# Banded attention in a fused block: probabilities transposed by TensorE, or scores computed a second time with keys on the partitions

## The chip, the cores and the metric

One core of a Trainium2 chip. The metric is the device time of one execution in microseconds; the kernel before was run three times (474.7, 474.78 and 477.93 us), and its time is their median, 474.78 us. The profile is of one more execution of 476.04 us.

## What is computed

A block of layers on x of 2 x 1024 tokens with 128 features. First comes banded attention on the layer-normed x, with 16 heads of 8 dimensions and a window of 64 tokens to either side:

```python
q = (x @ w_q.T + b_q).reshape(n, t_len, H, DH)      # k, v alike
pos = t_idx + r_idx - W                             # 129 keys for each query, W = 64
scores = jnp.einsum('nthd,ntwhd->nhtw', q, k[:, clip(pos)]) * scale
scores = jnp.where(valid, scores, -jnp.inf)         # pos outside the sequence
p = jax.nn.softmax(scores, axis=-1)
out = jnp.einsum('nhtw,ntwhd->nthd', p, v_win).reshape(n, t_len, d) @ w_o.T + b_o
```

Behind it stand, each with a residual, a mixture of 8 experts with top-1 routing, a selective state-space layer with a scan over the tokens, and the same mixture of experts again. The change touches the attention and the order of loads around it; the rest is as before.

## The kernel before

**First stage (0 to 37 us).** SP (the DMA queue) loads x in four chunks of 512 tokens, then seven weights and biases (L188 to L190), then constants for the masks. For each chunk VectorE makes the statistics, GpSimd the power (L330), ScalarE the centred x (L434); TensorE transposes it and ScalarE copies it to xT (L439). TensorE then projects q, k (L883) and v (L887) in f32. GpSimd has scaled w_q before (L340), behind a wait for all seven weights. q and k are split into three bf16 parts, high, middle and low: ScalarE makes part 0 (L456), VectorE the rest (L608), GpSimd part 1 (L362), VectorE part 2 (L618). Six products of parts stand for one f32 product (`TERMS`), so that one matmul over 6 x 8 rows makes the scores of a head. VectorE adds the bias to v (L610).

**Operand stacks.** SP stores each chunk's parts into two stacks in DRAM (L204, three DMAs for q and three for k, a part repeated as often as the six terms use it), shifts v by half a tile with two more DMAs (L207, L208), waits until all have landed, and loads for each tile of 128 tokens one q tile, two k tiles and one row of padding (L214 to L217). Tiles are double buffered: a load waits until the scores of the tile before the last are done.

**Attention loop (37 to 178 us).** 16 tiles, each of four units: two blocks of 64 queries (s) by two halves of the heads (c). A unit makes the scores of 8 heads against 192 keys (L899: 8 matmuls of 113 rows, mask rows included, 64 columns, 192 keys; two column halves of the array), the negated maxima on VectorE (L624), four exponentials on ScalarE with the maximum as bias (L463), six 128 x 128 transposes of the probabilities on TensorE (L905, L907), copies of them out of PSUM by VectorE (L647, 512 columns) and ScalarE (L477, 256 columns), and the product with v (L925: 12 f32 matmuls, 24 instructions, of 18 columns, in four strips of the array). v has a column of ones, so the sum comes with the product. For each tile GpSimd lays out v anew (L369, L373). The result is turned back (out_T L484, out_back L932) and divided by the sum (L634, L636) into `on`. TensorE's order is written by hand: scores of unit u+2, transposes of unit u, product of unit u-1.

**End of the stage.** TensorE transposes `on` in chunks (L979), multiplies by w_o (L990), and VectorE adds the result to x (L663). That addition waits for GpSimd's x + b_o (L396).

## Time and profile before

| what | us |
|---|---|
| median of three runs | 474.78 |
| the profiled execution | 476.04 |
| its span, first to last instruction | 474.2 |
| TensorE matmul busy | 363.2 (77%) |
| VectorE busy | 269.7 (57%) |
| ScalarE busy | 227.9 (48%) |
| GpSimd busy | 138.9 (29%) |
| granted TensorE clock, share of full speed | 0.846 |

Lines of the profile name the engine (PE is TensorE, PEld its weight load, DVE VectorE, ACT ScalarE, POOL GpSimd, SPq the DMA-issuing queue of SyncE), the line of the kernel and what is written from what. A time stands first for the start from the span's beginning and then for the duration. Idle time in brackets names who ended it. The chain is followed back from the last instruction: what each piece waited for.

### The profile page before, as it was taken

The numbers are of one execution on the slowest core, as the hardware profiler recorded it, in microseconds if no ns is written. First come the engines' busy times: TensorE is split into PE (matmuls) and PEld (weight loads), VectorE is DVE, ScalarE is ACT, GpSimd is POOL, SyncE is SP. The second block draws the span as 40 slices with busy tenths as digits, with TensorE's granted clock in tenths as the row PEclk, the third lists the DMA queues.
The fourth block names the chain that finished last, engine by engine and source line by source line (L and its number), as shares of the span: only waits on it lengthen the run. The fifth ranks groups of instructions, "written<-read, shape, count | busy, mean of one in ns | idle before, by whom it ended". The sixth has DMA issues, their size and how long they took to land.

```text
span 474.2 us, 10608 instructions
## 1 busy us (share of the span) xinstructions
PE 363.2 (77%) x4150; PEld 272.2 (57%) x4150; DVE 269.7 (57%) x688; ACT 227.9 (48%) x558; POOL 138.9 (29%) x239
## 2 busy tenths in 40 slices
PE   0757798599999956968899998068079698999960
PEld 0435576477777746855678776032077466777750
DVE  3485597488999967279906211333872897141112
ACT  2645698589999945421234441065543112344410
POOL 2544121112122142001660445360030026504460
PEclk9996899999999987565999999559655659999995
DMA  7799999988998977000114541600000001144416
GB/s 192 161 196 227 140 204 222 112 86 105 103 111 98 136 233 231 1 0 1 47 46 109 157 130 54 181 10 1 0 1 0 1 13 39 55 109 146 130 57 185
DMA packets 76909, 47.80 MB, mean 101 GB/s; under 512 B 44314, under 2 KB 72506, under 8 KB 76764
## 3 DMA queue, kind: packets, MB, share of 16 engines
q1 hardware_dynamic: 74508, 42.95, 47.0%
q0 software_dynamic: 2368, 4.41, 2.9%
q8 instruction: 21, 0.34, 0.3%
q14 instruction: 12, 0.10, 0.1%
HBM read 34.55 MB, written 16.35 MB: 107 GB/s over the span
## 4 chain that ended last, share of the span: by engine, by line
PE 42%; DVE 29%; DMA 12%; SPq 5%; issue 4%; ACT 4%; POOL 4%; POOLq 0%; DVEq 0%
PE psum L1080 7%; PE psum L1060 5%; DMA hidden<-in_padrow 5%; DVE ranking L744 5%; PE psum L905 5%; DVE ranking L742 4%; PE psum L899 3%; DVE pTa L647 3%; PE psum L925 3%; PE psum L1013 3%; PE psum L869 3%; DMA k_stack<-parts 2%; PE psum L1097 2%; PE psum L907 2%; PE psum L1004 2%
## 5 line engine op out<-in xcount | busy, mean ns | idle before, releaser
L463 ACT ACTIVATE pr<-psum,negm 128x192 f32<-128x192 f32 x256 | 86.9, 431 | 8.9 <-DVE negm L624 7.6
L624 DVE TENSOR_REDUCE negm<-psum 128x4 f32<-128x768 f32 x64 | 61.0, 955 | 21.0 <-PE psum L899 20.9
L410 POOL DMA_INDIRECT ex_out<-yg,number x42 | 39.4, 939 | 64.2 <-DVE yg L798 55.0
L405 POOL DMA_INDIRECT ex_in<-xn,slot_i x32 | 33.7, 1054 | 79.1 <-DVE slot_i L761 70.5
L510 ACT ACTIVATE hidden<-psum,b 128x512 f32<-128x512 f32 x32 | 22.0, 687 | 70.0 <-PE psum L1004 70.0
L647 DVE COPY pTa<-psum 128x512 f32<-128x512 f32 x64 | 43.8, 685 | 5.9 <-PE psum L907 4.1
L858 PE MATMUL psum<-ident,xn 128*128 128x128 f32 x64 | 16.4, 405 | 40.2 <-ACT xn L434 29.5
L899 PE MATMUL psum<-hidden,qt 113*64 113x192 bf16 x512 | 35.1, 263 | 15.2 <-DMA hidden<-in_padrow 13.2
L434 ACT ACTIVATE xn<-x,ln_shift,ln_rstd 128x128 f32<-128x128 f32 x64 | 26.3, 483 | 42.0 <-DVE ln_shift L591 41.9
L527 ACT ACTIVATE hidden<-psum,b 128x320 f32<-128x320 f32 x56 | 29.5, 527 | 34.6 <-PE psum L1060 34.0
L905 PE MATMUL psum<-ident,pr 128*128 128x128 f32 x256 | 43.0, 292 | 3.2 <-DVE pTa L647 2.7
L798 DVE TENSOR_TENSOR yg<-psum,b 128x128 f32<-128x128 f32 (+1 forms) x42 | 9.5, 281 | 58.4 <-PE psum L1080 58.4
L1080 PE MATMUL psum<-w,hidden 128*128 128x128 f32 (+1 forms) x336 | 42.6, 280 | 0.0
L1004 PE MATMUL psum<-xT,w 128*128 128x512 f32 x64 | 41.7, 739 | 0.8 <-DVE lg L706 0.8
L1013 PEld LDWEIGHTS psum<-w,hidden 128*128 128x128 f32 x256 | 34.3, 200 | 12.8 <-issue 12.6
L1080 PEld LDWEIGHTS psum<-w,hidden 128*128 128x128 f32 (+1 forms) x336 | 38.1, 173 | 3.0 <-issue 0.3
L369 POOL COPY va<-v 128x128 f32<-128x128 f32 x32 | 9.9, 310 | 95.9 <-PE psum L925 95.9
L477 ACT COPY pTb<-psum 128x256 f32<-128x256 f32 (+1 forms) x64 | 27.2, 426 | 20.2 <-PE psum L907 17.4
L858 PEld LDWEIGHTS psum<-ident,xn 128*128 128x128 f32 x64 | 11.3, 214 | 43.4 <-ACT xn L434 32.7
L905 PEld LDWEIGHTS psum<-ident,pr 128*128 128x128 f32 x256 | 28.9, 146 | 11.5 <-DVE pTa L647 5.8
L1013 PE MATMUL psum<-w,hidden 128*128 128x128 f32 x256 | 34.5, 284 | 0.0
L330 POOL TENSOR_TENSOR ln_rstd<-ln_var,ln_power 128x4 f32<-128x4 f32 x16 | 17.5, 1094 | 56.8 <-DVE ln_var L585 56.8
(159 smaller groups left out, 641.6 us busy)
## 6 DMA issues: line engine op xcount, KB each, us to landing
hidden<-k_stack SPq DMA_DIRECT2D x32, 288.0 KB
w<-in_W SPq DMA_DIRECT2D x32, 256.0 KB, 3.1
qt<-q_stack SPq DMA_DIRECT2D x16, 192.0 KB
ex_in<-in_empty SPq DMA_DIRECT2D x2, 1128.8 KB, 9.7
hidden<-ex_out SPq DMA_DIRECT2D x8, 256.0 KB, 3.8
xg<-ex_in SPq DMA_DIRECT2D x28, 64.5 KB, 2.4
hidden<-in_band_k SPq DMA_DIRECT2D x4, 384.0 KB
q_stack<-parts SPq DMA_DIRECT2D x4, 384.0 KB, 6.0
```

Source lines behind the costliest of these rows:

```text
L405: nc.gpsimd.indirect_dma_start(ex_in[f], bass.IndirectOffsetOnAxis(ap=slot_i[:, t:t + 1], axis=0), xn[:, t, :], None).then_inc(S["scattere ...
L410: nc.gpsimd.indirect_dma_start(ex_out[f], bass.IndirectOffsetOnAxis(ap=number[0:m, e, j:j + 1], axis=0), yg[0:m, e % 2, j, :], None).then_ ...
L463: ins = nc.scalar.activation(pr[:, b, h, KEYS * p:KEYS * (p + 1)], bank[2 * b + h][:, KEYS * p:KEYS * (p + 1)], ACT.Exp, bias=negm[:, b, j ...
L527: nc.scalar.activation(hT[:, e % 2, k, 0:CAP], bank[2 + k][:, 0:CAP], ACT.Relu, bias=b1[:, FC * e + k:FC * e + k + 1]).then_inc(S["r"], 1)
L624: V.tensor_reduce(negm[:, b, :].rearrange("p (h g) -> p h g", h=HALF), psum[:, 2 * b:2 * b + 2, 0:2 * KEYS].rearrange("p h (g k) -> p h g ...
L647: V.tensor_copy(pTa[:, j % 2].rearrange("p j q -> p (j q)"), bank[4]).then_inc(pta_ok, 1)
L858: ins = tr(bank[c % 2][:, P * t:P * (t + 1)], xn[:, TPC * c + t, 0:D], ident[:])
L899: ins = mm(bank[2 * b + h][Q * m:Q * (m + 1), KEYS * p:KEYS * (p + 1)], qt[:, i, head, Q * s:Q * (s + 1)], kt[0:BROWS, i, s, head, :], sta ...
L905: tr(bank[4][:, P * g:P * (g + 1)], pr[:, b, g // 2, 2 * P * (g % 2):2 * P * (g % 2) + P], ident[:])
L1004: mm(bank[4 + k % 2], w1[:, 0, P * k:P * (k + 1)], xcols(c), start=True, stop=True).then_inc(S["h0"], 1)
L1013: ins = mm(bank[6 + c % 2][:, D * t:D * (t + 1)], hT[:, c % 2, k, P * t:P * (t + 1)], w2[:, 0, D * k:D * (k + 1)], start=k == 0, stop=k == ...
L1080: ins = mm(bank[6 + b][0:m, D * j:D * (j + 1)], hT[:, b, k, at:at + m], w2[:, b, D * k:D * (k + 1)], start=k == 0, stop=k == FC - 1)
```

## The change

**Loads.** x and the weights are interleaved: x chunk 0, ident, w_q, b_q, x chunk 1, w_k, b_k, x chunk 2, w_v, two halves of b_v, x chunk 3. GpSimd's scaling waits for five of them, TensorE's v projection for the other three. The DRAM stacks go. Two stacks for all 2048 tokens stand in SBUF: row 64 r + 8 d + n holds, for half r of the heads, dimension d and term n, the 8 heads side by side. They are filled from `parts` by 12 DMAs a chunk, each from 128 partitions into every eighth one. The columns of w_q and w_k are ordered on the host so that partition 64 r + 8 d + j holds head j of the half.

**Maxima as a term.** Terms 6 and 7 of row d = 0 hold the negated maximum of a query in a high and a low bf16 part, with ones on the keys' side; the second scores then come out with the maximum subtracted and go straight through the exponential, with keys on the partitions as the product with v needs them. The maxima go GpSimd (split) to VectorE (32 x 32 transposes) to SP (four stores to a small DRAM stack, wait, two loads into the q stack), for each pair of blocks. The mask is a product of an identity with a band, in the same accumulation.

**The loop.** 32 blocks of 64 tokens, written out without a loop. Scores run 6 blocks ahead (`AHEAD`) of the transposed scores; the product with v runs two behind. V is laid out once (`vv`). delta, bt and ct of the state-space layer lie in the probabilities' buffer and are cleared when the last `on` is done. Some constants (w_out, A_log, b_in) come padded from the host, and 15 constants are loaded between the tiles' maxima.

```diff
 @block.sync
+            def spread(made, c, part):
+                sp.wait_ge(made, 2 * (c + 1))
+                for w, dst in enumerate((qs, ks)):
+                    for n, term in enumerate(TERMS):
+                        if term[w] == part:
+                            sp.dma_start(dst[n:P:DH, :, CH * c:CH * (c + 1)], parts[:, w, part, CH * c:CH * (c + 1)]).then_inc(stack_in[c], 16)
+            def chunk(c):
+                for part, made in enumerate((part0, part1, part2)):
+                    spread(made, c, part)
+            for c in range(NCH - 1):
+                chunk(c)
+            def maxima_rows(i):
+                b = i % 2
+                sp.wait_ge(mt_ok, i + 1)
+                for k in range(2):
+                    for m in range(2):
+                        at = P * i + Q * k
+                        sp.dma_start(m_stack[:, m, at:at + Q].rearrange("r (e t) -> e r t", e=2), mt[Q * m:Q * (m + 1), b, k, :]).then_inc(max_out[b], 16)
+                sp.wait_ge(max_out[b], 64 * (i // 2 + 1))
+                for r in range(HALF):
+                    sp.dma_start(qs[Q * r + NTERM:Q * r + NTERM + 2, :, P * i:P * (i + 1)],
+                                 m_stack[8 * r:8 * (r + 1), :, P * i:P * (i + 1)].rearrange("(w g) m t -> w (g m) t", w=2)).then_inc(max_in[i % 4], 16)
+            for i in range(NT):
+                maxima_rows(i)
+                if i == 1:
+                    chunk(NCH - 1)
+                if 6 <= i < 11:
+                    constants(3 * (i - 6), 3 * (i - 5))
 @block.gpsimd
+            step(nc.gpsimd.memset(vv[:].rearrange("p b c g w -> p (b c g w)"), 0.0))
             rstd(0, 0)
...
+            def maxima_parts(i):
...
+                nc.gpsimd.tensor_copy(part[:, :, :, 0, :], negm[:, b]).then_inc(mp_hi, 1)
+                pool.wait_ge(mp_hi, i + 1)
+                nc.gpsimd.tensor_tensor(part[:, :, :, 1, :], negm[:, b], part[:, :, :, 0, :], ALU.subtract).then_inc(mp_ok, 1)
+            for i in range(NT):
+                maxima_parts(i)
+            pool.wait_ge(on_ok, NT)
+            for z in (delta, bt, ct):
+                ins = nc.gpsimd.memset(z, 0.0)
+            step(ins)
             pool.wait_ge(consts, 16 * N_CONST)
 @block.scalar
+            def probs(b):
+                keys = window(b)
+                cols = slice(Q * (keys[0] - b + 1), Q * (keys[-1] - b + 2))
+                for c in range(2):
+                    u = 2 * b + c
+                    act.wait_ge(sT_done, u + 1)
+                    if c == 0 and b >= 4:
+                        act.wait_ge(pv_done, b - 2)
+                    for r in range(HALF):
+                        got = bank[4 + (2 * u + r) % 3][:, 0:2 * KEYS].rearrange("p (g k) -> p g k", g=2)
+                        nc.scalar.activation(prT[:, b % 4, c, 2 * r:2 * (r + 1), cols], got[:, :, cols], ACT.Exp).then_inc(exp_ok, 1)
 @block.vector
                 for w in range(2):
                     dve.wait_ge(part1, 2 * c + w + 1)
                     V.tensor_tensor(parts[:, w, 2, CH * c:CH * (c + 1)], rest[:, c % 2, w], parts[:, w, 1, CH * c:CH * (c + 1)], ALU.subtract).then_inc(part2, 1)
+                for m in range(2):
+                    half = slice(Q * m, Q * (m + 1))
+                    V.tensor_tensor(vv[half, blocks * c:blocks * (c + 1)].rearrange("p b c g w -> p b (c g) w")[:, :, :, VW * m:VW * m + DH],
...
+            for b in range(AHEAD):
+                for c in range(2):
+                    maxima(b, c)
+                if b % 2 == 0 and b >= 2:
+                    maxima_T(b // 2 - 1)
+            for t in range(NBLK + 3):
+                b = t + AHEAD
+                if b < NBLK:
+                    maxima(b, 0)
+                if b % 2 == 0 and b <= NBLK:
+                    maxima_T(b // 2 - 1)
+                if t >= 4 and t % 2 == 0:
+                    out_norm(t // 2 - 2)
+                if b < NBLK:
+                    maxima(b, 1)
 @block.tensor
+            def banded(out, b):
+                edges = [s for s in (0, 1) if 0 <= b + 2 * s - 1 < NBLK and (b + 2 * s - 1) // BPB == b // BPB]
+                for r in range(HALF):
+                    for m in range(2):
+                        to = out[r][Q * m:Q * (m + 1), 0:2 * KEYS].rearrange("p (g s k) -> p g s k", g=2, s=3)
+                        if len(edges) == 2:
+                            mm(to[:, :, 0:3:2, :], eye[Q * r:Q * (r + 1), :], band[Q * r:Q * (r + 1)], start=True, stop=False, skip_group_check=True)
...
+            def products(out, b, c, fixed, moving):
+                keys = window(b)
+                for p in range(2):
+                    for r in range(HALF):
                         for m in range(2):
+                            j, own = 4 * c + 2 * p + m, slice(Q * r, Q * (r + 1))
+                            at = KEYS * p + Q * (keys[0] - b + 1)
+                            ins = mm(out[r][Q * m:Q * (m + 1), at:at + Q * len(keys)], fixed[own, j, Q * b:Q * (b + 1)],
+                                     moving[own, j, Q * keys[0]:Q * (keys[-1] + 1)], start=False, stop=True, skip_group_check=True)
+                return ins
+            def scores(b, c):
+                u = 2 * b + c
+                if c == 0 and (b == 0 or (b + 1) % (CH // Q) == 0 and b + 1 < NBLK):
+                    pe.wait_ge(stack_in[(b + 1) // (CH // Q)], 16 * 2 * NTERM)
+                if u >= 2:
+                    pe.wait_ge(neg_ok, u - 1)
...
+                products(out, b, c, qs, ks).then_inc(s_done, 1)
+            def scores_T(b, c):
+                u = 2 * b + c
+                if c == 0 and (b == 0 or b % 2 == 1 and b + 1 < NBLK):
+                    i = (b + 1) // 2
+                    pe.wait_ge(max_in[i % 4], 32 * (i // 4 + 1))
+                if u >= 1:
+                    pe.wait_ge(exp_ok, 2 * u - 1)
...
+                products(out, b, c, ks, qs).then_inc(sT_done, 1)
+            def times_v(q):
+                keys = window(q)
+                if q % 2 == 0 and q >= 2:
+                    pe.wait_ge(on_ok, q // 2)
+                pe.wait_ge(exp_ok, 4 * (keys[-1] + 1))
...
             pe.wait_ge(rest1, 2 * NCH)
+            pe.wait_ge(v_ok, 2 * NCH)
+            for t in range(NBLK + 3):
+                for c in range(2):
+                    if t + AHEAD < NBLK:
+                        scores(t + AHEAD, c)
+                    if t < NBLK:
+                        scores_T(t, c)
+                    if c == 0 and t >= 4 and t % 2 == 0:
+                        out_back(t // 2 - 2)
+                if 2 <= t < NBLK + 2:
+                    times_v(t - 2)
```

## Rows read from the trace of the kernel before

**Rows 1.** Two stages: us; busy (count) of PE, PEld, DVE, ACT, POOL; clock; DMA; GB/s.

```profile
37.20:178.60 141.40, 122.68 (x2471) 92.86 (x2472) 111.86 (x160) 112.35 (x338) 31.07 (x111) 0.93 0.98 150
178.60:474.20 295.60, 224.62 (x1617) 169.50 (x1616) 137.82 (x464) 100.49 (x192) 91.09 (x87) 0.79 0.23 67
```

**Rows 2.** The chain that ended last, attention stretch: start, us, what.

```profile
29.09 7.96 DMA hidden<-in_padrow
45.60 9.60 DMA hidden<-in_padrow
85.63 7.04 DMA hidden<-in_padrow
...
107.29 0.45 PE psum L899 x8
107.74 0.59 PE psum L905 x4
108.32 0.22 PE psum L907 x2
108.54 0.46 PE psum L925 x24
```

**Rows 3.** Timeline of VectorE, the copy of one unit and of 32 units later.

```profile
101.17 0.68 DVE L647 COPY pTa<-psum 128x512 f32<-128x512 f32 x1
...
160.70 0.68 DVE L647 COPY pTa<-psum 128x512 f32<-128x512 f32 x1
```

**Rows 4.** Groups of instructions, 0 to 180 us: busy us, mean ns of one.

```profile
L463 ACT ACTIVATE pr<-psum,negm 128x192 f32<-128x192 f32 x256 | 86.9, 431 | 8.9 <-DVE negm L624 7.6
L624 DVE TENSOR_REDUCE negm<-psum 128x4 f32<-128x768 f32 x64 | 61.0, 955 | 21.0 <-PE psum L899 20.9
L647 DVE COPY pTa<-psum 128x512 f32<-128x512 f32 x64 | 43.8, 685 | 5.9 <-PE psum L907 4.1
L477 ACT COPY pTb<-psum 128x512 f32<-128x512 f32 x15 | 8.8, 585 | 12.9 <-PE psum L907 12.0
```

**Rows 5.** Timeline of the first stage: GpSimd, ScalarE, VectorE.

```profile
5.41 1.04 POOL L330 TENSOR_TENSOR ln_rstd<-ln_var,ln_power 128x4 f32<-128x4 f32 x1 [4.58 <-DVE ln_var L585]
9.62 0.56 POOL L340 TENSOR_SCALAR wq<-wq 128x128 f32<-128x128 f32 x1 [3.16 <-DMA bv<-in_b_v]
13.42 0.56 ACT L439 COPY xT<-psum 128x512 f32<-128x512 f32 x1
14.70 1.63 POOL L350 MEMSET va<- 128x1836 f32 x1
17.96 0.69 ACT L456 ACTIVATE parts<-psum,bk 128x512 bf16<-128x512 f32 x1 [0.84 <-PE psum L883]
32.64 0.68 DVE L610 TENSOR_TENSOR ranking<-psum,bv 128x512 f32<-128x512 f32 x1
```

**Rows 6.** Timeline of the DMA queue of SP, a chunk's first stores and one weight.

```profile
4.83 0.43 SPq L190 DMA_DIRECT2D bk<-in_b_k  x1
21.28 1.63 SPq L204 DMA_DIRECT2D q_stack<-parts  x3
```

**Rows 7.** One stretch in which only chunk 0's stores move: last columns DMA share, GB/s.

```profile
22.00:27.50 5.50, 4.08 (x20) 2.54 (x19) 3.47 (x6) 3.94 (x9) 1.23 (x2) 1.00 0.98 315
```

**Rows 8.** DMA issues: count, KB each, median us to landing.

```profile
bin_raw<-in_ssm_b_in SPq DMA_DIRECT2D x6, 0.1 KB, 1.8
v<-ranking SPq DMA_DIRECT2D x8, 128.0 KB, 5.8
```

**Rows 9.** Timeline around the end of the attention and of GpSimd's clearing.

```profile
40.20 0.94 POOL L384 MEMSET ct<- 48x1024 f32 x1
...
170.18 4.51 POOL L396 TENSOR_TENSOR x<-x,bo 128x2048 f32<-128x2048 f32 x1
178.25 0.29 DVE L636 TENSOR_TENSOR on<-pTb,rden 128x128 f32<-128x128 f32 x1
181.24 0.69 DVE L663 TENSOR_TENSOR x<-x,psum 128x512 f32<-128x512 f32 x1 [2.69 <-PE psum L990]
```

More of the change, by code:

```diff
@@ L65, with window @@
 A_EPS = 1e-4
+def window(b):
+    return [k for k in (b - 1, b, b + 1) if 0 <= k < NBLK and k // BPB == b // BPB]
 def build(nc, a):
@@ L236, in _ @@
-            chunk_stored(2)
-            chunk_stored(3)
-            with sp.Fori(3, NT // 2) as k:
-                for b in range(2):
-                    load(2 * k + b, b)
-            for dst, src in ((earlier, a["earlier"]), (wo, a["w_oT"]), (bo, row(a["b_o"])), (bout, row(a["ssm_b_out"])),
-                             (rw, a["router_wT"]), (b1, a["b1"]), (b2, row(a["b2"].rearrange("e d -> (e d)"))),
-                             (order8, a["order8"]), (trash, a["trash"]), (win, a["ssm_Win"]), (cw, a["ssm_conv_w"]), (cb, col(a["ssm_conv_b"]))):
-                sp.dma_start(dst[:], src).then_inc(consts, 16)
@@ new lines, in constants @@
+            def constants(first, last):
+                for dst, src in ((earlier, a["earlier"]), (wo, a["w_oT"]), (bo, row(a["b_o"])), (bout, row(a["ssm_b_out"])),
+                                 (rw, a["router_wT"]), (b1, a["b1"]), (b2, row(a["b2"].rearrange("e d -> (e d)"))),
+                                 (order8, a["order8"]), (trash, a["trash"]), (win, a["ssm_Win"]), (cw, a["ssm_conv_w"]), (cb, col(a["ssm_conv_b"])),
+                                 (wout, a["ssm_Wout"]), (a_log, a["ssm_A_log"]), (bin_raw, a["ssm_b_in"]))[first:last]:
+                    sp.dma_start(dst[:], src).then_inc(consts, 16)
@@ L380, in _ @@
[L380 to L392 removed]
+            nc.gpsimd.memset(base[:], 0.0)
@@ L481, in out_T @@
-            def out_T(i, b):
-                act.wait_ge(pv_done, UNITS * i)
-                nc.scalar.copy(oT[:].rearrange("p g q -> p (g q)"), bank[6 + b][:, 0:2 * P]).then_inc(oT_ok, 1)
-            act.wait_ge(neg_ok, 1)
-            probs(0)
-            for j in range(2 * UNITS):
-                unit(0, j, first=True)
-            with act.Fori(1, NT // 2 - 1) as k:
-                for j in range(2 * UNITS):
-                    unit(k, j)
-            for j in range(2 * UNITS):
-                unit(NT // 2 - 1, j, last=True)
@@ L640, in unit @@
-            def unit(k, j, first=False, last=False):
-                u = 2 * UNITS * k + j
-                if j % UNITS == 3 and not (first and j == 3):
-                    out_norm(2 * k + j // UNITS - 1, u)
-                if not (last and j >= 6):
-                    maxima(j, u + 2)
-                dve.wait_ge(pt_done, u + 1)
-                V.tensor_copy(pTa[:, j % 2].rearrange("p j q -> p (j q)"), bank[4]).then_inc(pta_ok, 1)
-            maxima(0, 0)
-            maxima(1, 1)
-            for j in range(2 * UNITS):
-                unit(0, j, first=True)
@@ L653, in _ @@
-            with dve.Fori(1, NT // 2 - 1) as k:
-                for j in range(2 * UNITS):
-                    unit(k, j)
-            for j in range(2 * UNITS):
-                unit(NT // 2 - 1, j, last=True)
-            out_norm(NT - 1, UNITS * NT + 1)
+                dve.wait_ge(v_done, c + 1)
+                if c == 0:
+                    dve.wait_ge(vv_clear, 1)
+                blocks = CH // Q
+                for m in range(2):
+                    half = slice(Q * m, Q * (m + 1))
+                    V.tensor_tensor(vv[half, blocks * c:blocks * (c + 1)].rearrange("p b c g w -> p b (c g) w")[:, :, :, VW * m:VW * m + DH],
+                                    bank[6 + c % 2][half, :].rearrange("p (b g d) -> p b g d", b=blocks, d=DH),
+                                    bv[half, :].rearrange("p (g d) -> p g d", d=DH).unsqueeze(1).to_broadcast([Q, blocks, 8, DH]), ALU.add).then_inc(v_ok, 1)
@@ L955, in _ @@
+                ins.then_inc(o_back, 1)
             pe.wait_ge(rest1, 2 * NCH)
+            pe.wait_ge(v_ok, 2 * NCH)
             pe.wait_ge(xT_ok[0], NCH)
-            pe.wait_ge(pv_clear, 1)
             pe.wait_ge(band_in, 16 * 6)
-            scores(0, 0)
-            scores(1, 0)
-            for j in range(2 * UNITS):
-                unit(0, j, first=True)
-            with pe.Fori(1, NT // 2 - 1) as k:
-                for j in range(2 * UNITS):
-                    unit(k, j)
-            for j in range(2 * UNITS):
-                unit(NT // 2 - 1, j, last=True)
```

373 lines of the change are left out of this document (135 added, 238 removed).

## The prediction, made before the change was run

> **What bounds the kernel now.** I read the split by stage first: of the 476.04 us of the profiled execution, 474.2 are span and 1.8 lie around it. Then I read the attention stretch: from 37.2 to 178.6 it takes 141.4 us [rows 1]; what stands behind it (295.6 us) is code that the change leaves alone, save for one wait at its head. So the question is where the first residual (L663, now at 181.24 [rows 9]) will start. The chain that ended last says what fills the stretch: three waits of TensorE for a tile's operands, 7.96, 9.60 and 7.04 us, which are loads queued behind the stores to the DRAM stacks, and else a steady loop of 0.45 (scores), 0.59 + 0.22 (transposes) and 0.46 us (times V), 1.72 us of TensorE [rows 2]. Its period is (160.70 - 101.17) / 32 = 1.86 us a unit, 7.44 us a tile of 128 tokens [rows 3]; TensorE is full and ScalarE and VectorE nearly so (112 us each of 141) [rows 1]. The steady loop is 64 x 1.86 = 119 us, the waits make the other 22.
>
> **The change, part by part.**
>
> *The loop, TensorE.* The four probability transposes' time (0.81 us a unit, 3.2 a tile) goes. In its place the scores are computed a second time with keys on the partitions. A tile now has 8 units (2 blocks x 2 halves x scores and transposed scores), each of 12 matmuls: 4 mask matmuls of 256 columns and 8 products of 192, all on 64 rows by 64 columns, 2560 columns against 1536 in the old 8. Times V stays 48 matmuls a tile (4 x 0.46 = 1.84), out_back about 0.4. No row shows 64-row matmuls in two row halves. If only the column halves overlap, as the old scores did, a unit costs 0.45 x 12/8 = 0.68 to 0.45 x 2560/1536 = 0.75; if all four quarters do, half, 0.34 to 0.38. The times-V row is the nearer one for four regions at once: four 32-column strips take 24 instructions in 0.46 us, 19 ns each, against 56 ns in two strips [rows 2]. I take 0.40 and keep 0.34 and 0.72 as ends. The Trainium skill (TensorEngine Tiling (Array Packing), Key Properties) says that different tiles load weights and multiply in parallel; by it the unit is at the low end, 0.36. No row here shows it for row halves.
> TensorE a tile: 8 x 0.40 + 1.84 + 0.4 = 5.45 us. The present loop runs 8% over its sum of pieces (1.86 to 1.72), so 5.9; to this I add 0.6 where times_v of an even block waits for on_ok (out_T on ScalarE, out_back, then reciprocal and product on VectorE behind a maximum of 0.95): 6.5 us a tile, 3.25 a block.
>
> *The other engines.* VectorE loses the copy of 4 x 0.685 a tile and keeps 4 maxima of 0.955; with transpose and normalising about 4.7. ScalarE has 8 exponentials of 384 columns in place of 16 of 192 (0.43 mean) and loses 4 copies; one of 384 lies between those 0.43 and the copy of 512 columns (0.585), I take 0.49; 8 x 0.49 + 0.4 = 4.3 [rows 4]. GpSimd's splitting of a tile's maxima, two operations on 16 columns, hides under a maximum. All lie under TensorE's 6.5. Without the cover (TensorE at its low end, 5.0) VectorE's 4.7 is next.
>
> *The maxima's way through SP.* New on the path: each tile's maxima go VectorE, SBUF to DRAM in 4 stores, back in 2 loads, and transposed scores of block t wait for the pair (t+1)/2. SP waits for the stores' landing before the loads; behind that wait stand the next tile's round, chunk 3's fill, the constants and the expert weights. An issue is 1.63 / 3 = 0.54 at a busy queue, 0.43 + 0.04 otherwise [rows 6]; I take 0.47. A landing takes 1.8 (small load) to 5.8 (128 KB from SBUF in a full queue) [rows 8]; the small one is nearer, and I take 2.2. A round is 5 x 0.47 + 2.2 = 4.55 us, under the 6.5 of a tile; with the constants (3 issues, five times) 6.0, still under.
>
> *The prologue.* Weights: five DMAs, not seven, stand ahead of GpSimd's scaling (L340, now 9.62 behind b_v), and they are issued after one or two pieces of x, not four. The last lands near 7.0, so the scaling, the next rstd, shift and centring come 2.5 us earlier: the first xT at 10.9 for 13.42 [rows 5]. The vv memset (4608 columns; 1836 take 1.63, so 4.1 us from 0.8) ends at 4.9, ahead of rstd at 5.41: hidden by 0.5, and each us more would be paid. Behind it VectorE has more to do: V's result is added in two operations of 64 partitions with 512 columns each (2 x 0.68 for 0.68), last in each chunk. The last, now at 32.64 to 33.3 [rows 5], ends at 33.4 again, and TensorE waits for it (v_ok 8) before any score.
>
> *The fill.* 12 DMAs a chunk of 128 KB each, 1.57 MB, in place of 6 stores and 4 tiles' loads. SP: 12 x 0.47 = 5.6 us a chunk from 16.1 on (the second part 0 ends at 18.65 today [rows 5], 2.5 earlier then); the present 1 KB stores moved 315 GB/s [rows 7], so 5.0 us a chunk. Chunk 0 lands by 24 to 26, before 33.4: the wait of 7.96 goes, and V is late next. Chunks 1 and 2 are issued by 33.5. The sum goes by 5.6. The Trainium skill (SBUF — State Buffer, Door 1: The DMA port swizzle) says that a partition's number picks its port; partitions n, n+8, n+16... reach 8 ports of 16, 218 GB/s. By it a chunk takes 7.2 us (an estimate from that page) and the sum rises by some 1.5, as only chunk 3 then stands before a waiting store.
>
> *The start of the loop.* Scores of 6 blocks run ahead at VectorE's pace, 0.96 a unit, from 33.4. maxima_T(0) stands behind six maxima: 34.3 + 5.8 + 0.2 = 40.3. SP: four stores to 42.2, landed 43.9, loads to 44.9, landed 46.5: block 0's transposed scores start. Pair 1: made 44.2, landed 51. Then SP issues chunk 3 (12 x 0.47) to 55.0, and only then pair 2: its stores land behind the chunk's packets at 59, its loads at 62. Block 3 waits for it: about 6 us of new stall. From 62 no pair is late (pair 3 at 66 for 68.5).
>
> *The end.* Blocks 3 to 25: 23 x 3.25 = 74.8, to 136.8. The last six have no scores beside them and go at ScalarE's 2.3: 150.6. Last times_v, out_T, out_back, normalising: 3.0, so the last on at 153.6 (now 178.5). Here a wait is added: GpSimd waits for all 16 on, then clears delta, bt and ct (3 x 0.945, now at 38 to 41 beside other work), then makes trash and x + bo (0.3 + 4.5), which L663 needs: 153.6 + 2.85 + 4.8 + 0.2 = 161.5. Today L663 starts 2.7 after the last on, so this takes back 5.2 [rows 9].
> Sum: 161.5 for 181.24, 19.7 us less: 476.0 - 19.7 = 456.3. The profiled execution lies 1.3 above the median of 474.78, so on the median 455.0.
>
> **The rivals.**
> *R1, the row halves do not overlap.* For it: no row shows them doing so; the old scores' 56 ns a matmul. Against: four strips at 19 ns. A unit is then 0.70, a tile (8 x 0.70 + 2.24) x 1.08 = 8.47, a block 4.23: 62 + 97.4 + six blocks of 2.72 (16.3) + 3.0 + 7.9 = 186.6, 5.4 later than now: 480 on the median, at the edge of what can be told.
> *R2, the maxima's round trip is the bound (slower).* Place: SP, between the fourth store and the first load. For it: 5.8 for DMAs out of SBUF [rows 8]; no row shows stores of 64-byte pieces into DRAM. Against: the queue is then nearly empty, and small loads land in 1.8. With landing L the last pair is in at 40.3 + 5.6 + 7 (constants) + 16 x (2.35 + L) + 2; 7 for three blocks, 3 and 7.9 follow. It bounds from L = 4.1 on (a round of 6.5), reaches today's 181.2 at 4.4, and at 5.8 gives 203: 498 on the median.
> *R3, sixteen receiving partitions take the fill slowly.* For it: all present fast stores leave 128 partitions for DRAM; the stretch as a whole moves 150 GB/s. Against: 1 KB pieces at 315. At 105 GB/s, a third, a chunk takes 15 us: chunk 2 lands at 64, pair 0 behind it at 68, pair 2 behind chunk 3 at 90 for 62: 28 us, 483. At 10 us a chunk it costs 8.5; no gain is left from 13 us on.
>
> **How the numbers follow.** A measurement of this kernel can tell about 1% from no change, so faster ends at 470, slower begins at 480. Forecast 0.68, its own range 442 (unit 0.34, no stall for on_ok) to 469 (unit 0.55). R1 0.12: 0.03 faster by over 1% (a partial overlap), 0.05 within, 0.04 slower. R2 0.10, slower. R3 0.10, half within, half slower. So faster 0.71, same 0.10, slower 0.19. The range, 438 to 486, takes in R1 and R3 and leaves out R2 and the far ends, 0.2 at most.
>
> **What would show it.** In the profile after: scores start near 33.4 behind V's last addition, not behind a DMA; 12 score matmuls start within 0.40 us (0.72 is R1); about 6.5 us a tile from the fourth block on with TensorE the fullest; SP's rounds near 4.6 us with VectorE's transposes ahead of them (R2 if TensorE waits at every second block for the loads); one wait of some 6 us behind chunk 3; the fill's DMAs landing within 6 us a chunk; L663 some 8 us behind the last on, behind GpSimd. The forecast is wrong if the stretch from the first score to the last on is not near 120 us, and its reason is wrong if the gain comes at another place.

## The result, and the profile after

The changed kernel takes 460.15 us (median of 4 runs, 456.83 to 462.91) where the kernel before takes 475.14 beside it: a ratio of 0.9675, 95% interval 0.9639 to 0.9711. The forecast was 455.0, so the gain is 15 us where 19.7 were forecast; the time lies in the range on record, and faster by over 1% was the likeliest case. The profiled execution of after took 461.33 us, 1.2 over its median; its span is 459.5. The sum on record was 456.3 for such an execution, so 5.0 us are to be found.

The stages first (from the first score to the last normalised tile in four pieces, then the part from the first residual on):

```profile
33.50:46.70 13.20, 8.92 (x156) 4.71 (x156) 11.67 (x16) 0.00 (x0) 1.25 (x6) 0.50 0.77 143
46.70:65.80 19.10, 7.27 (x176) 4.99 (x176) 5.90 (x7) 4.80 (x12) 0.42 (x2) 0.59 0.33 87
65.80:133.70 67.90, 57.28 (x2190) 42.52 (x2194) 46.72 (x79) 42.59 (x103) 5.01 (x24) 0.96 0.11 22
133.70:161.00 27.30, 17.63 (x531) 12.46 (x528) 2.83 (x11) 11.87 (x30) 0.00 (x0) 0.74 0.64 204
...
168.70:459.50 290.80, 219.56 (x1590) 165.33 (x1590) 137.86 (x464) 98.04 (x186) 91.09 (x88) 0.79 0.20 60
```

Against [rows 1] the part behind the first residual is nearly as long as before (290.8 for 292.96), so nearly all that changed lies ahead of it. There are two stretches in which TensorE is not the bound: the second, 7.27 us busy of 19.1 at a granted clock of 0.59, and the fourth, 17.63 of 27.3 at 0.74 with the DMA engines busy at 0.64. TensorE's timeline says where in them it stood still (what it waited for is in brackets):

```profile
33.57 0.32 PE L871 MATMUL psum<-band,eye 64*64 64x128 bf16 x4 [5.11 <-DVE vv L580]
...
46.72 0.32 PE L871 MATMUL psum<-band,eye 64*64 64x128 bf16 x4 [1.72 <-DMA stacks<-m_stack]
...
51.29 0.43 PE L868 MATMUL psum<-band,eye 64*64 64x256 bf16 x4 [2.39 <-DMA stacks<-m_stack]
...
65.88 0.43 PE L868 MATMUL psum<-band,eye 64*64 64x256 bf16 x4 [9.13 <-DMA stacks<-m_stack]
...
121.87 0.86 PE L919 MATMUL psum<-prT,vv 128*18 128x64 f32 x48
...
127.42 0.86 PE L919 MATMUL psum<-prT,vv 128*18 128x64 f32 x48
128.22 0.30 PE L868 MATMUL psum<-band,eye 64*64 64x256 bf16 x4
...
128.51 0.28 PE L868 MATMUL psum<-band,eye 64*64 64x256 bf16 x4
...
147.57 0.85 PE L919 MATMUL psum<-prT,vv 128*18 128x64 f32 x24 [1.89 <-issue]
...
157.51 1.68 PE L919 MATMUL psum<-prT,vv 128*18 128x64 f32 x51 [3.28 <-issue]
```

The first four rows are the start that the prediction drew (33.4, 46.5, 51 and 62): three are on it within 0.3 us and block 3 is 3.9 late. From 121.87 to 127.42 is one tile, 5.55 us, and from 128.22 to 128.51 one unit, 0.29. The last two rows are new: TensorE pauses inside one block's 48 instructions (24 are issued, then nothing for 1.89 us), and "issue" says that it waited for nothing that the profile shows.

SP's queue, from the timeline (issues in a row count as one, their time is that of all):

```profile
15.36 24.37 SPq L211 DMA_DIRECT2D stacks<-parts  x36
39.78 2.23 SPq L227 DMA_DIRECT2D m_stack<-mt  x4
43.91 1.32 SPq L230 DMA_DIRECT2D stacks<-m_stack  x2
45.27 2.08 SPq L227 DMA_DIRECT2D m_stack<-mt  x4
48.70 1.25 SPq L230 DMA_DIRECT2D stacks<-m_stack  x2
50.00 9.73 SPq L211 DMA_DIRECT2D stacks<-parts  x12
59.78 2.16 SPq L227 DMA_DIRECT2D m_stack<-mt  x4
...
101.95 2.10 SPq L227 DMA_DIRECT2D m_stack<-mt  x4
...
108.12 2.09 SPq L227 DMA_DIRECT2D m_stack<-mt  x4
...
139.95 0.57 SPq L249 DMA_DIRECT2D ex_in<-in_empty  x1
```

SP issues the fill from 15.36 to 39.73, 36 DMAs at 0.68 us each on the mean (in the chain 0.61 of issue and 0.04 between two). A round is 45.27 to 50.00, 4.73 us (2.08 issue, 1.35 until the stores have landed, 1.25 issue; in other rounds the middle part is up to 1.9); with three constants it is 101.95 to 108.12, 6.17. Chunk 3 takes SP 9.73 us.

The end, from the timelines of VectorE and GpSimd; it answers to [rows 9]:

```profile
160.67 0.29 DVE L608 TENSOR_TENSOR on<-psum,rden 128x128 f32<-128x128 f32 x1
161.02 2.73 POOL L366 MEMSET prT<- 48x1024 f32 x3 [27.52 <-DVE on L608]
...
164.21 4.51 POOL L371 TENSOR_TENSOR x<-x,bo 128x2048 f32<-128x2048 f32 x1
168.75 0.69 DVE L630 TENSOR_TENSOR x<-x,psum 128x512 f32<-128x512 f32 x1 [7.79 <-POOL x L371]
```

The first residual (L630, L663 before) is at 168.75 for 181.24, 12.5 us earlier where 19.7 were forecast. What releases it, last of all, is GpSimd's addition.

### The profile page after: what moved, and what is told of

The parts are those of the page before. It is cut to its first block, busy times and chain, and to the rows that moved or that the text cites. A ratio compares the mean times of both kernels' runs of the same rounds, so it can differ in the third digit from the quotient of the medians.

```text
span 459.5 us, 11317 instructions
## 1 busy us (share of the span) xinstructions
PE 331.7 (72%) x4822; PEld 243.9 (53%) x4822; DVE 227.5 (50%) x642; ACT 175.0 (38%) x365; POOL 122.4 (27%) x148
## 4 chain that ended last, share of the span: by engine, by line
PE 39%; DVE 22%; SPq 11%; issue 10%; DMA 8%; ACT 5%; POOL 4%; POOLq 0%; DVEq 0%
PE psum L1055 8%; PE psum L1035 7%; PE psum L988 5%; DVE stacks L711 5%; DVE stacks L709 4%; SPq L211 4%; DMA m_stack<-mt 4%; PE psum L979 3%; SPq L227 3%; PE psum L836 3%; ACT xn L409 2%; SPq L230 2%; DVE st L542 2%; PE psum L825 2%; PE psum L1072 2%
## 5 line engine op out<-in xcount | busy, mean ns | idle before, releaser
L445 ACT ACTIVATE prT<-psum 128x384 f32<-128x384 f32 (+1 forms) x128 | 54.1, 474 | 63.2 <-PE psum L881 62.9
L591 DVE TENSOR_REDUCE negm<-psum 128x4 f32<-128x768 f32 (+1 forms) x64 | 57.8, 920 | 34.3 <-PE psum L881 33.9
L868 PE MATMUL psum<-band,eye 64*64 64x256 bf16 x448 | 36.7, 316 | 22.4 <-DMA stacks<-m_stack 13.8
L881 PE MATMUL psum<-stacks 64*64 64x192 bf16 (+1 forms) x1024 | 45.6, 267 | 0.0
L1055 PE MATMUL psum<-w,stacks 128*128 128x128 f32 (+1 forms) x336 | 42.6, 280 | 0.0
L825 PE MATMUL psum<-ident,xn 128*128 128x128 f32 x64 | 16.8, 414 | 35.6 <-ACT xn L409 35.6
L979 PE MATMUL psum<-xT,w 128*128 128x512 f32 x64 | 40.8, 725 | 0.8 <-DVE lg L673 0.8
L988 PEld LDWEIGHTS psum<-w,stacks 128*128 128x128 f32 x256 | 34.3, 201 | 12.8 <-issue 12.6
L1055 PEld LDWEIGHTS psum<-w,stacks 128*128 128x128 f32 (+1 forms) x336 | 38.1, 173 | 3.0 <-issue 0.3
L919 PE MATMUL psum<-prT,vv 128*18 128x64 f32 x1472 | 29.9, 233 | 9.9 <-issue 5.2
L988 PE MATMUL psum<-w,stacks 128*128 128x128 f32 x256 | 34.5, 285 | 0.0
L1035 PE MATMUL psum<-xgT,w 128*128 128x320 f32 x112 | 33.8, 445 | 0.0
L868 PEld LDWEIGHTS psum<-band,eye 64*64 64x64 bf16 x448 | 13.8, 112 | 36.8 <-DMA stacks<-m_stack 15.2
L881 PEld LDWEIGHTS psum<-stacks 64*64 64x64 bf16 x1024 | 31.8, 121 | 0.9
L919 PEld LDWEIGHTS psum<-prT,vv 128*18 128x18 f32 x1472 | 23.7, 104 | 16.1 <-DVE on L608 7.9
```

The source lines that it names most:

```text
L445: nc.scalar.activation(prT[:, b % 4, c, 2 * r:2 * (r + 1), cols], got[:, :, cols], ACT.Exp).then_inc(exp_ok, 1)
L591: V.tensor_reduce(negm[:, (b // 2) % 2, b % 2, :, 2 * c:2 * (c + 1)], psum[:, 2 * (u % 2):2 * (u % 2) + 2, 0:2 * KEYS].rearrange("p r (g k ...
L825: ins = tr(bank[c % 2][:, P * t:P * (t + 1)], xn[:, TPC * c + t, 0:D], ident[:])
L868: mm(to[:, :, 0:3:2, :], eye[Q * r:Q * (r + 1), :], band[Q * r:Q * (r + 1)], start=True, stop=False, skip_group_check=True)
L881: ins = mm(out[r][Q * m:Q * (m + 1), at:at + Q * len(keys)], fixed[own, j, Q * b:Q * (b + 1)], moving[own, j, Q * keys[0]:Q * (keys[-1] + ...
L919: ins = mm(bank[7][32 * g:32 * g + PAIR, at:at + Q], vv[:, k, c, g, :], prT[:, k % 4, c, g, Q * s:Q * (s + 1)], start=k == keys[0], stop=k ...
```

## The experiments

Each kernel is the changed one with one edit, or several where it says so. All are compared with the kernel before; the starts of the last normalised tile and of the first residual are from each kernel's profiled execution. e4 stands apart: it was run once, 497.0 us with its bursts, and only its trace is used.

| kernel | us, median | ratio to before, 95% interval | last normalised tile | first residual |
|---|---|---|---|---|
| the change | 460.15 | 0.9675 (0.9639 to 0.9711) | 160.67 | 168.75 |
| e1 late expert loads | 455.14 | 0.9550 (0.9516 to 0.9583) | 152.80 | 160.87 |
| e10 short packets | 476.27 | 1.0005 (0.9974 to 1.0036) | 152.76 | 160.83 |
| e2 addition ahead | 452.03 | 0.9482 (0.9453 to 0.9512) | 161.81 | 164.35 |
| e3 chunk 3 on ScalarE's queue | 457.76 | 0.9588 (0.9539 to 0.9637) | 157.18 | 165.24 |
| e5 one constant a round | 455.99 | 0.9581 (0.9554 to 0.9608) | 155.35 | 163.42 |
| e7 old order of loads | 461.83 | 0.9703 (0.9662 to 0.9743) | 160.90 | 168.98 |
| e8 row halves one by one | 462.98 | 0.9732 (0.9692 to 0.9771) | 159.91 | 167.98 |
| e6 = e1 + e2 + e3 + e5 | 442.25 | 0.9298 (0.9269 to 0.9328) | 148.07 | 150.12 |
| e9 = e1 + e2 + issues in the gap | 438.59 | 0.9233 (0.9186 to 0.9279) | 142.06 | 145.29 |

**e1, the expert loads wait for the last normalised tile.** This is about the pauses at the end.

```diff
+            sp.wait_ge(on_ok, NT)
             for f in range(2):
                 sp.dma_start(ex_in[f][0:SLOTS, :], a["empty"]).then_inc(zeroed[f], 16)
```

> SP waits for the last normalised block before it issues the four clearing DMAs and the first expert weights; nothing else moves. Theory A (TensorE's two pauses inside the product with v, 1.9 and 3.3 us near 146 and 154, are waits for its instructions, which arrive by DMA behind these transfers, and the slow clock after them follows from the pauses): the pauses go, the clock stays full to about 150, the last normalising ends near 154 instead of 161, and the time falls by 5 to 8 us. Theory B (the pauses are the end of the loop itself, its semaphores or the drained pipeline): they stay and the time is within 1%. Theory C (the transfers are needed early): the pauses go but routing or the first expert then waits for weights, and the gain at the first residual is lost by the first expert product.

The pauses at the end are gone. TensorE's waits from 134 us on hold no "issue" row for L920 (L919 of after), and the last two blocks' 80 recorded instructions run through in 1.31 us, with the clock at 1.00 where after had 0.50 from 150 us on. The first residual comes 7.9 us earlier and the time falls by 5 to 6, the rest being given back behind it. What TensorE lacked is shown by the packets between 145.2 and 154.7 us, first in after, then in e1 (queue, packets, MB, share):

```profile
q1 hardware_dynamic: 107, 2.56, 84.7%
```

```profile
q1 hardware_dynamic: 8, 0.29, 9.8%
q8 instruction: 2, 0.03, 1.3%
```

In after no instruction packet arrives for those 9.5 us; in e1 two do. The queue q8 moves 38 packets, 0.62 MB, over the span: 16 KB each, 254 matrix and weight instructions of TensorE to a packet if all of it is TensorE's (2 x 4822 of them). A tile has some 390, so by this estimate one packet lasts 3.6 us of the loop; from 66 to 133.7 us 16 came, one in 4.2 us. The kernel before moved 21 packets for 2 x 4150 instructions, and none between 80 and 162 us, where its attention runs as a loop. The Trainium skill (Runtime: NRT & Kernel Launch, Instruction fetch mechanics) has the sequencer fetch code in 16 KiB blocks over a DMA queue of its own and calls the cost mostly hidden. The sizes agree with this trace; hidden it was, but for one "issue" wait of 0.9 us in the loop, until the end.

The packets' own times tie the two together. In after, instruction packets start at 138.0, 145.10 and 154.81 us and nothing comes between, where those before were 3.6 to 4.1 us apart; the last two take 0.99 and 1.23 us, and TensorE goes on at 147.57 and 157.51, each 1.5 us behind the end of one. The same holds for each of the nine "issue" pauses inside times V near the end of e2, e3, e5, e7 and e8: TensorE goes on 1.4 to 1.7 us behind the end of an instruction packet. e1 has such a pause in its loop, 2.38 us up to 105.72: the packet before it starts 6.1 us after its forerunner, beside the 512 KB load of the experts' biases, which goes in packets of 4 KB and takes the DMA engines' share to 0.85 from 101 to 102 us.

**e10, the same bytes in short packets.** This is to tell the packets' length from the traffic.

```diff
-sp.dma_start(ex_in[f][0:SLOTS, :], a["empty"])
+sp.dma_start(ex_in[f][0:SLOTS, :].rearrange("(p t) d -> t p d", t=4), a["empty"].rearrange("(p t) d -> t p d", t=4))
...
```

> The changed kernel, with the four DMAs that clear the experts' buffers cut into rows of 512 and 516 bytes (a strided order on both sides) in place of the long contiguous packets; the same bytes, from the same place in SP's queue. Theory A, TensorE's pauses of 1.9 and 3.3 us inside times V come from its instruction fetch standing behind those long packets (no fetch packet between 145.1 and 154.8 us): with short packets the fetches go in between as in the rest of the loop, some 4 us apart, the pauses are under 0.5 us in all, the last normalised tile comes near 153.5 us, the first residual near 161.5, 453 to 455 us. Theory B, the traffic itself holds TensorE up (its operands, or the clock that falls to 0.50 from 150 us on): the pauses stay, or spread over a longer time as the short packets take longer; first residual 167 to 170, 459 to 462 us.

In the same place in SP's queue, the clearing in rows of 512 and 516 bytes leaves TensorE without a pause: last tile 152.76, first residual 160.83, as in e1, though 30% of the DMA engines' time goes to this traffic and two instruction packets come through. So theory A's pauses and times up to the first residual hold, and the same clears do no harm in this form. But the form changes two things at once: the packets are short, and the engines are busy to 0.30 where after has 0.85. Which of the two lets the instruction packets through is not shown. The time that theory A gave does not hold: 476.27. The timeline of SP and the waits of TensorE from 160 us on show where it went:

```profile
140.56 0.66 SPq L249 DMA_DIRECT2D ex_in<-in_empty  x1
141.26 14.99 SPq L250 DMA_DIRECT2D ex_out<-in_zeros  x1
156.29 12.82 SPq L249 DMA_DIRECT2D ex_in<-in_empty  x1
169.15 16.04 SPq L250 DMA_DIRECT2D ex_out<-in_zeros  x1
185.23 12.80 SPq L261 DMA_DIRECT2D w<-in_W  x1
```

```profile
PE psum L979 <- DMA w<-in_W: 23.6, 1, 23.6
```

The first clear is issued in 0.66 us, near the 0.57 it took in after; each of the four issues behind it holds SP for 13 to 16 us in place of 0.6, the last of them a weight load that the edit leaves as it was. So what is slow is to issue behind such a DMA. The experts' weights leave at 185 to 199 us in place of 143, and TensorE waits 23.6 us for them at L979. What the short packets gave at the attention's end they took back there, and more.

**e2, GpSimd adds x + bo while it waits.**

```diff
+pool.wait_ge(consts, 16 * N_CONST)
+pool.wait_ge(xn_a[0], NCH)
+step(nc.gpsimd.tensor_scalar(xn[:, :, D], trash[:], float(SLOTS), None, ALU.subtract))
+nc.gpsimd.tensor_tensor(x[:], x[:], bo[:].unsqueeze(1).to_broadcast([P, NT, D]), ALU.add).then_inc(bo_added, 1)
 pool.wait_ge(on_ok, NT)
 for z in (delta, bt, ct):
     ins = nc.gpsimd.memset(z, 0.0)
 step(ins)
```

(The two operations stood behind the memsets.)

> GpSimd adds the output bias to x (4.5 us) and writes the slot column before its wait for the last normalised block, and clears the three buffers behind it. Theory A (the addition behind the wait stands on the path, as the prediction had it): the first residual starts 2.7 to 3 us behind the last normalising instead of 7.8, the time falls by 5 us. Theory B (TensorE's output projection is then late by itself, as the clock is low there): 1 to 3 us. Theory C: the addition in the loop holds VectorE's instructions back by 4 us, as it did in the kernel before, and the time does not change.

The addition runs at 135.75 beside the loop, where VectorE's product at 137.07 still takes 0.29 us (theory C is out), and the first residual waits 2.25 us for TensorE's projection, no longer for GpSimd:

```profile
164.35 0.69 DVE L630 TENSOR_TENSOR x<-x,psum 128x512 f32<-128x512 f32 x1 [2.25 <-PE psum L965]
```

That is 2.5 us behind the last tile (161.81) for 8.1: 5.5 us gained. The ratio gives 9; the profiled execution is the longest of the four (456.80 for 450.38 to 452.94) and has pauses of 4.05 and 0.54 us, so by how much the others' pauses differ stays open.

**e3, chunk 3 from ScalarE's queue**, issued ahead of its first exponential.

```diff
 # SP
-if i == 1:
-    chunk(NCH - 1)
 # ScalarE, ahead of its wait for v_ok
+for part, made in enumerate((part0, part1, part2)):
+    act.wait_ge(made, 2 * NCH)
+    for w, dst in enumerate((qs, ks)):
+        for n, term in enumerate(TERMS):
+            if term[w] == part:
+                act.dma_start(dst[n:P:DH, :, CH * (NCH - 1):CH * NCH], parts[:, w, part, CH * (NCH - 1):CH * NCH]).then_inc(stack_in[NCH - 1], 16)
```

> The 12 DMAs that fill the last chunk are issued from ScalarE's queue before its first exponential instead of from SP between the second and third pair of maxima. Theory A (the wait of 9.1 us before block 3 is SP's issuing of these DMAs, 9.7 us): that wait falls under 1 us, block 3 starts near 57 instead of 65.9, the first pair comes 1 to 3 us later because chunk 2 shares the DMA engines with the last chunk; the time falls by 6 to 9 us. Theory B (the data path into sixteen partitions is the limit, not the issuing): the wait moves to the first pair, block 0 starts 7 us later, the time falls by under 3 us.

The 9.13 us at block 3 are gone, but half of them come back at block 0 (timeline of all engines; L872 and L875 are L868 and L871 of after):

```profile
40.85 5.39 SPq L227 DMA_DIRECT2D m_stack<-mt  x4
49.52 1.33 SPq L230 DMA_DIRECT2D stacks<-m_stack  x2
...
52.14 0.32 PE L875 MATMUL psum<-band,eye 64*64 64x128 bf16 x4 [6.41 <-DMA stacks<-m_stack]
...
56.93 0.43 PE L872 MATMUL psum<-band,eye 64*64 64x256 bf16 x4 [2.62 <-DMA stacks<-m_stack]
```

Pair 0's four stores take 5.39 us of SP's queue for 2.23 and have landed by 49.5 for 43.9, behind the packets of two chunks. All waits for the maxima in the attention sum to 10.8 us for 15.8: 5 us gained. A second queue takes the issues off SP, but its packets then stand ahead of pair 0's stores.

**e4, the fill by itself:** four bursts of 12 DMAs behind the stored output, each waited for. The first copies `parts` into every eighth partition as the fill does, the second into all 128, the third is the first with half the columns, the fourth is the first with six DMAs on ScalarE's queue.

```diff
+for w, dst in enumerate((qs, ks)):
+    for n in range(NTERM):
+        sp.dma_start(dst[n:P:DH, :, 0:CH], parts[:, w, 0, 0:CH]).then_inc(bursts[0], 16)
+sp.wait_ge(bursts[0], 16 * 12)
...
```

> The changed kernel, with four bursts of 12 DMAs out of SBUF into SBUF behind the stored output, where nothing else runs, each burst waited for: (1) 128 KB each into 16 partitions (every eighth), as the fill; (2) 128 KB each in the same 1 KB pieces into all 128 partitions; (3) as 1 with half the columns, 64 KB each; (4) as 1, six from SP and six from ScalarE's queue. Theory A, the fill is bound by SP's issue (0.61 + 0.04 us a DMA): bursts 1, 2 and 3 take 12 x 0.65 = 7.8 us of issue each, and burst 4 about half of it, 4 us to the last issue, landing soon after. Theory B, it is bound by where the packets land (205 to 223 GB/s seen in the fill, packets of about 0.09 us): burst 1 takes 1.57 MB at 218 GB/s = 7.2 us however issued, so burst 4 as long as burst 1 from first issue to last landing, burst 2 lands in about 5 us at 315 GB/s behind a shorter issue, burst 3 in half of 1. Where issue and landing are of one size (7.8 and 7.2), burst 4 tells them apart, and burst 2 whether the landing partitions set the issue time too.

SP's issues, and the stretches in which bursts 1 and 4 move (no engine is busy; last columns DMA share, GB/s):

```profile
456.82 7.69 SPq L310 DMA_DIRECT2D stacks<-parts  x12
466.36 7.59 SPq L314 DMA_DIRECT2D stacks<-parts  x12
475.50 7.62 SPq L318 DMA_DIRECT2D stacks<-parts  x12
484.61 3.95 SPq L321 DMA_DIRECT2D stacks<-parts  x6
```

```profile
458.00:466.00 8.00, 0.00 (x0) 0.00 (x0) 0.00 (x0) 0.00 (x0) 0.00 (x0) 0.50 0.72 197
...
485.60:493.90 8.30, 0.00 (x0) 0.00 (x0) 0.00 (x0) 0.00 (x0) 0.00 (x0) 0.50 1.06 190
```

Bursts 1 to 3 take 7.6 to 7.7 us of issue, whatever the bytes and the partitions: 0.64 us a DMA, theory A's number. Burst 4 is issued in half of that and moves no faster, 8.3 us for 8.0 at a DMA share of 1.06 for 0.72: theory B's. Both limits lie close together, so either alone would have left a chunk at 7.6 to 8.3 us. That it is the sixteen receiving partitions that set the landing isn't shown by itself, as burst 2, into 128, is held by its issue too. The Trainium skill (SBUF — State Buffer, Door 1: The DMA port swizzle) gives eight ports 189 GB/s measured at 1 MiB, 218 as the limit. Burst 4, the one that its landing holds, shows 190; burst 1's 197 is paced by the issue.

**e5, one constant behind each of fifteen rounds** in place of three behind each of five.

```diff
-if 6 <= i < 11:
-    constants(3 * (i - 6), 3 * (i - 5))
+if i >= 1:
+    constants(i - 1, i)
```

> One constant is loaded behind each of 15 pairs of maxima instead of three behind five of them. Theory A (between 89 and 119 us the loop goes at SP's pace, 6.15 us a tile, because three issues stretch a round of 4.75; without them it goes at 5.55): the tiles there take 5.5 to 5.6 us, the last normalising comes 3 us earlier, the time falls by 2 to 4 us. Theory B (the slower tiles there have another cause, such as the 512 KB load of the expert biases): tiles stay at 6.1 and the time within 0.3%.

TensorE's waits for the maxima between 66 and 134 us, after and then e5 (us in total, times, longest):

```profile
PE psum L868 <- DMA stacks<-m_stack: 11.2, 4, 9.1
...
PE psum L871 <- DMA stacks<-m_stack: 0.3, 1, 0.3
```

```profile
PE psum L868 <- DMA stacks<-m_stack: 7.4, 1, 7.4
```

Without block 3's the constants' waits were 11.2 - 9.1 + 0.3 = 2.4 us, and they are gone. The first residual gains 5.3. Beside the 2.4, block 3's stall is 1.7 shorter and the pauses inside times V 3.2 (2.0 for 5.2, since the loads meet the end of the loop elsewhere), less 1.9 of "issue" waits inside the scores. So the constants explain under half of what this edit gained.

**e7, the first loads in the order of before** (all pieces of x, then all eight weights, and GpSimd's scaling waits for them).

```diff
-tokens_of(0)
+for c in range(NCH):
+    tokens_of(c)
...
+            pool.wait_ge(v_weights, 16 * N_VWEIGHT)
```

> The order of the first loads as before the change: all four pieces of x first, and all eight small weights ahead of GpSimd's scaling of the query weights. Theory A, the prediction's prologue term: the scaling waits for the last weight again, the first transposed input comes about 2.5 us later (near 13.4 us), the first score near 36 us in place of 33.6, and because the fill's issue by SP is one chain of 0.65 us a DMA behind it, pair 0's maxima move by as much: 2 to 3 us more, 462 to 463 us. Theory B, the fill's 36 issues and not the inputs set when block 0 can start (SP is busy from 15.4 to 39.7 us without a gap): first score later but block 0's transposed scores still near 46.7 us, the time within 1 us of 460.

The first transposed input is copied at 12.68 for 10.55, the first score comes at 35.52 for 33.57, block 0 at 48.13 for 46.72, block 3 at 66.71 for 65.88; the time is 461.83, its interval overlaps that of after. The edit is worth 2 us at the first score and under 1 at block 3, where SP's issues decide: between the theories, nearer to B.

**e8, the row halves one after the other** in a unit's products.

```diff
-                for p in range(2):
-                    for r in range(HALF):
+                for r in range(HALF):
+                    for p in range(2):
```

> The products of a unit in another order: all of one row half, then all of the other, where the changed kernel alternates between the row halves. Theory A, the overlap of the row halves comes from neighbours in the instruction stream that lie in different quarters of the array: with four products in a row in one row half only its two column halves overlap, and a unit goes from 0.30 us to between 0.40 and 0.60; 8 units a tile make a tile 0.8 to 2.4 us longer, 5.55 to 6.4-8; the loop gets 10 to 30 us longer: 468 to 485 us. Theory B, TensorE's queue runs each quarter for itself, however the instructions are mixed: the unit stays near 0.30 us and the time within 2 us of 460.

```profile
128.18 0.30 PE L868 MATMUL psum<-band,eye 64*64 64x256 bf16 x4
128.31 0.33 PE L881 MATMUL psum<-stacks 64*64 64x192 bf16 x8
128.48 0.28 PE L868 MATMUL psum<-band,eye 64*64 64x256 bf16 x4
```

A unit is 0.30 us, as in after (TensorE's timeline). The quarters overlap in either order: theory B. The median is 2.8 us longer, the intervals overlap, and the first residual is 0.8 earlier; what the median adds lies behind the attention and isn't explained.

**e6, four edits at once** (e1, e2, e3, e5).

> All four earlier edits at once (late expert loads, the addition ahead, chunk 3 on ScalarE's queue, one constant behind each round). Theory A, the four costs lie one behind the other on the path to the first residual (7.4 us of TensorE pauses, 5.3 us of GpSimd's addition, some 5 us less waiting at blocks 0 to 3, some 4 us of constants in SP's round): the gains of the single runs by their ratios (5.9, 9, 4 and 4.5 us, 23 in all) nearly add, less some 3 us because the shorter pauses were part of the single gains: 437 to 442 us, the last normalised tile near 146 us and the first residual some 2.5 us behind it. Theory B, the single gains share one cause (the loads meet the loop's end at another moment each time, so that any shift shortens the pauses): together they give hardly more than the best of them, 448 to 452 us.

442.25 us, 0.25 outside theory A's range; the last tile is 2 us later than it said. e3's wait at block 0 stays (6.66 us for 1.72 in after), which is more than enough for that. Theory B is out.

**e9, SP's gap.** Between a round's stores and its loads SP waits for the stores to land. Here it issues two DMAs there: a sixth of chunk 3 in each of six rounds, then two constants in each. With e1 and e2, without e3 and e5.

```diff
+                if 1 <= i < 7:
+                    for w, n, part in last_chunk[2 * (i - 1):2 * i]:
+                        sp.dma_start((qs, ks)[w][n:P:DH, :, CH * (NCH - 1):CH * NCH], parts[:, w, part, CH * (NCH - 1):CH * NCH]).then_inc(stack_in[NCH - 1], 16)
+                if i >= 7:
+                    constants(2 * (i - 7), 2 * (i - 6))
                 sp.wait_ge(max_out[b], 64 * (i // 2 + 1))
```

> The best of the earlier edits (late expert loads, the addition ahead), with chunk 3 and the constants issued by SP two at a time between a round's four stores and its two loads, where SP otherwise waits 1.8 us for the stores to land; chunk 3 in six pieces from the second round on, as its columns are first read for block 23's keys. Theory A, the stores' landing is a gap that two issues (1.3 us) fill for nothing: block 0 starts near 46.7 and block 1 near 51 us as in the changed kernel, no stall of 9.1 us at block 3, rounds stay near 4.8 us, under a tile's 5.55; the last normalised tile near 142 us and the time 434 to 438 us. Theory B, what is issued in the gap goes to the same queue as the stores and the loads behind it, so that a chunk's 128 KB (0.6 to 0.7 us each) lands before the loads do: a round grows to 6.1 us or more, and some 8 of the tiles go at that pace, about 6 us: 441 to 446 us, no better than all edits of before at 442.

SP's timeline:

```profile
46.46 2.09 SPq L227 DMA_DIRECT2D m_stack<-mt  x4
48.58 1.22 SPq L230 DMA_DIRECT2D stacks<-parts  x2
49.91 1.30 SPq L235 DMA_DIRECT2D stacks<-m_stack  x2
51.26 2.11 SPq L227 DMA_DIRECT2D m_stack<-mt  x4
```

With two pieces of chunk 3 in it the round is 4.80 us (4.73 without): theory A. No wait for the maxima is left after block 1's 2.9 us; the last tile is at 142.06, and the time is 438.59, 0.6 over theory A's range and the best of all: 7.7% under the kernel before, 4.6% under the change. Its interval and e6's overlap by a hair.

## Where the prediction held, and the steps that missed

The sum's own steps against the profiled execution, in us; the differences add up to the 5.0 but for rounding:

| step | on record | measured | difference |
|---|---|---|---|
| first score, behind V's last addition | 33.4 | 33.6 | +0.2 |
| from there to block 3 | 28.6 | 32.3 | +3.7 |
| blocks 3 to 25 | 74.8 | 67.8 | -7.0 |
| last six blocks, last tile | 16.8 | 27.0 | +10.2 |
| first residual behind the last tile | 7.9 | 8.1 | +0.2 |
| the rest of the span, not looked into | 293.0 | 290.8 | -2.2 |

- *The prologue and the first rounds held.* V's addition bounds the first score, and block 0 and pair 1 came where they were put. The round was 4.73 for 4.55. That block 0 was on time is luck in one step: the issues of chunks 1 and 2 were to end by 33.5 and ended at 39.73, held by the mis-sized issue of the next point, and pair 0's maxima happened to be ready just then, at 39.62 (VectorE's timeline):

```profile
39.37 0.25 DVE L600 STREAM_TRANSPOSE mt<-mp 128x64 bf16<-128x64 bf16 x1
```

- *Block 3: the mechanism was right, the issue mis-sized.* The wait behind chunk 3 is there, 9.1 us for 6. An issue was taken at 0.47 from a small weight's load [rows 6]; the fill's take 0.65, and two long ones (1.11 and 1.78 us) made chunk 3's twelve 9.73 us for 5.6, all of the difference. A faster issue alone would have saved some 1.4 us (an estimate), as e4's burst 4 needs 8.3 us to land.
- *The loop: the term of a unit was mis-sized, and what was next took part of it back.* 0.40 was taken; it is 0.29, below the low end of 0.34. The Trainium skill's rule (TensorEngine Tiling (Array Packing), Key Properties) was the nearer one, and the trace agrees: four quarters at once, in either order (e8). A tile takes 5.55 us for 6.5. The constants' round, 6.0 on record and 6.17 measured, was "still under" 6.5 but is over 5.55: 2.4 us (e5). That is R2's mechanism in small; with a landing of 1.8 it never became the bound elsewhere.
- *The last six blocks: a step that the prediction lacked.* It let the attention's end run at ScalarE's pace with nothing beside it. The expert weights it named only as things that wait behind the rounds, the clearing of the experts' buffers not at all. They are also traffic: 5.3 MB from 139.95 on, in long packets, and no instruction packet came for 9.5 us, while the attention's code is now unrolled. That cost 5.2 us in two pauses and the granted clock, 0.50 from 150 us on (block 29's times V takes 1.49 us for 0.86). e1 takes 8.2 us off this stretch and e10 as much, which shows that this traffic, in its long packets and at its full rate, is the cause. That the instruction fetch is the link follows from timing: all eleven pauses near the end, in six kernels, are over 1.4 to 1.7 us behind an instruction packet. No run held back the fetch alone. The other 2.0 us of this step (18.8 in e1 for 16.8 on record) stay open.
- *GpSimd's added wait held,* 8.1 us behind the last tile for 7.9, and e2 takes 5.5 of it away.
- *R1 and R3 are out* as forecast times, but a limit near R3's is real: 8.3 us a chunk by the landing (burst 4), 7.7 by the issue. R2's time at a landing of 5.8 is a slip: 203 against 181.24 makes 497 on the median, not 498.

The 7.0 us by which the loop was overpriced hid half of the 13.9 that the start and the end cost more; that the sum came so near is luck to that extent.

## What to carry to other kernels

When a loop is unrolled, look at what large transfers run beside it and at when the instruction packets come: large clears and weight loads belong behind the last tight block (e1), as long as their reader doesn't then wait (e10). Price an issue from a DMA of the same shape, and where a queue waits for a landing, put other issues into that gap (e9). Behind a wait that is added on another engine only the work that needs it should stand (e2).

## What was not expected of the hardware

- Twelve 64-row matmuls of 192 and 256 columns take 0.29 us on four quarters, in whichever order; at the granted clock of 0.50 (block 3, after a stall of 9.1 us) the same unit takes 0.54, from 65.88 to 66.42.
- A DMA of 64 or 128 KB out of SBUF costs SP 0.64 us of issue whether 16 or 128 partitions receive it; behind one of 1 MB in rows of 512 or 516 bytes the next issue holds SP for 13 to 16 us (e10).
- TensorE's granted clock is 0.50, the 1.2 GHz level, from 33.5 to 46.7 us, behind the 5.1 us for V; from 65.8 to 69.9, behind the 9.1 us at block 3; and from 150 to 160, behind the first pause, where e1 has 1.00. So each of these stalls cost more than its length.
- TensorE goes on 1.4 to 1.7 us behind the end of the instruction packet that ends an "issue" pause near the loop's end, in six kernels.
